# Triangular attention masks as identity matmuls into the score banks, in place of VectorE products

## What was changed

The mask becomes a bf16 tile of zeros and -1e9. Ahead of the scores of each round, TensorE multiplies the identity with it into the triangular parts of both groups' banks. These matmuls begin the accumulation (`start`) in the place of the first scores' matmul of a bank, the scores add to them, and the exponential turns the masked places to zero. VectorE's products and the semaphore for them go. Where neither step of a group has a triangle, its first score matmuls still begin the bank.

```diff
--- before.py
+++ after.py
@@ -62,8 +62,8 @@
     return [(0, 256, 2 * b + r)]
 
 
-def masked(g):
-    return any(step_of(s)[2] in (0, 1, 4) for s in (2 * g, 2 * g + 1))
+
+TRIANGLES = {0: (0, 256, 0), 1: (128, 128, 0), 4: (0, 128, 128)}
 
 
 def edge(g):
@@ -202,9 +202,6 @@
 
 XSLOT = [0, 1, 2, 0, 1, 2, 0, 1, 0, 1]
 XNEXT = {0: 3, 1: 4, 2: 5, 3: 6, 4: 7, 6: 8, 7: 9}
-MASKS = {}
-for _g in range(NC * GP):
-    MASKS[_g] = MASKS.get(_g - 1, 0) + masked(_g)
 NSLOT = NT + 3
 
 
@@ -239,8 +236,8 @@
         [r.reshape(NC, 128).T for r in rope], axis=1).astype(np.float32)), "cs_c").ap()
     ident_c = nc.inline_tensor(np.eye(128, dtype=np.float32), "ident_c").ap()
     ii, jj = np.indices((128, 128))
-    mask_c = nc.inline_tensor(np.concatenate(
-        [(ii >= jj), (ii <= jj)], axis=1).astype(np.float32), "mask_c").ap()
+    mask_c = nc.inline_tensor(np.where(np.concatenate(
+        [(ii >= jj), (ii <= jj)], axis=1), 0.0, KILL).astype(np.float32), "mask_c").ap()
     ceps_c = nc.inline_tensor(np.full((128, 1), 1e-5, np.float32), "ceps_c").ap()
 
     guards = []
@@ -309,7 +306,7 @@
     cn = enter(A, "cn", [128, 256])
     cst = [[enter(A, f"cst_{s}{i}", [128, 256], BF16) for s in ("hi", "lo")] for i in range(2)]
     rope_sb = [enter(A, f"rope{i}", [128, 256]) for i in range(2)]
-    mask = enter(A, "mask", [128, 256])
+    mask = enter(A, "mask", [128, 256], BF16)
     ones = enter(A, "ones", [128, 64], BF16)
     cs = enter(A, "cs", [128, 16])
     bcol = enter(A, "bcol", [128, 32])
@@ -422,7 +419,6 @@
     s_wlo = sem("weights_lo")
     s_turn = sem("wq_turned")
     s_bias = sem("bias_step")
-    s_mask = sem("probs_masked")
     s_p = sem("probs_split")
     s_cfree = sem("ctx_normed")
     s_clo = sem("ctx_lo_done")
@@ -514,11 +510,29 @@
                                   wfr[:, i * 128:(i + 1) * 128], ident[:])
             ins.then_inc(s_pj, 1)
 
-        def scores(g):
+        def triangles(g):
+
             if g >= 2:
                 e.wait_ge(s_exp, g - 1)
             else:
                 once(s_lo, NEARLY)
+            if g == 0:
+                e.wait_ge(s_init, 4)
+            started = False
+            for st in range(2):
+                r = step_of(2 * g + st)[2]
+                if r not in TRIANGLES:
+                    continue
+                c0, n, m0 = TRIANGLES[r]
+                for h in range(2):
+                    o = h * 512 + st * 256 + c0
+                    e.matmul(sps[g % 2][:, o:o + n], identh[:], mask[:, m0:m0 + n],
+                             start=(not started), stop=False, skip_group_check=True)
+                started = True
+
+        def scores(g):
+
+            begun = any(step_of(2 * g + st)[2] in TRIANGLES for st in range(2))
             for st in range(2):
                 c, b, r = step_of(2 * g + st)
                 qtile, qo = qslot(c, b // 2)
@@ -534,8 +548,9 @@
                                 sps[g % 2][:, h * 512 + st * 256 + p0:h * 512 + st * 256 + p0 + n],
                                 ktile[r0:r0 + 64, k0 + kx:k0 + kx + 128],
                                 qtile[r0:r0 + 64, q0 + qx:q0 + qx + n],
-                                start=(kx == 0 and qx == 0), stop=(kx == 512),
-                                tile_position=(r0, 0))
+                                start=(not begun and kx == 0 and qx == 0), stop=(kx == 512),
+                                tile_position=(r0, 0), skip_group_check=True)
+                        begun = True
             ins.then_inc(s_sc, 1)
 
         def weigh(g):
@@ -594,6 +609,9 @@
             elif kind == "wt":
                 transpose_wf(ev)
             elif kind == "S":
+                if ev[1] % 2 == 0:
+                    triangles(ev[1])
+                    triangles(ev[1] + 1)
                 scores(ev[1])
             elif kind == "PV":
                 weigh(ev[1])
@@ -772,8 +790,6 @@
                 if g >= NPB:
                     e.wait_ge(s_pv, 2 * g - 2 * NPB + 2)
                 e.wait_ge(s_exp, g + 1)
-                if masked(g):
-                    e.wait_ge(s_mask, MASKS[g])
                 ident_act(ph[g % NPB][:], pf[g % 2][:]).then_inc(s_phi, 1)
             elif kind == "C":
                 q = ev[1]
@@ -894,19 +910,6 @@
             e.wait_ge(s_wa, 8 * k + 8)
             e.tensor_tensor(s3(wfr[:]), s3(wfr[:]), spread_to(wfs[:, 16:32], 16),
                             op=ALU.mult).then_inc(s_wfd, 1)
-
-        def mask_probs(g):
-            e.wait_ge(s_exp, g + 1)
-            for st in range(2):
-                r = step_of(2 * g + st)[2]
-                if r not in (0, 1, 4):
-                    continue
-                c0, n, m0 = {0: (0, 256, 0), 1: (128, 128, 0), 4: (0, 128, 128)}[r]
-                p = pf[g % 2][:].rearrange("p (h q) -> p h q", h=2)[
-                    :, :, st * 256 + c0:st * 256 + c0 + n]
-                m = mask[:, m0:m0 + n].unsqueeze(1).broadcast_to([128, 2, n])
-                ins = e.tensor_tensor(p, p, m, op=ALU.mult)
-            ins.then_inc(s_mask, 1)
 
         def bias_residual(t):
             if t == 0:
@@ -1011,8 +1014,7 @@
                 if ev[1] == 0:
                     e.wait_ge(s_const, 48)
                     e.tensor_copy(identh[:], ident[:]).then_inc(s_init, 1)
-                if masked(ev[1]):
-                    mask_probs(ev[1])
+                    e.tensor_copy(mask[:], cn[:]).then_inc(s_init, 1)
             elif kind == "P":
                 g = ev[1]
                 if g >= NPB:
@@ -1153,7 +1155,7 @@
                 for h in range(2):
                     load_x(XNEXT[ev[1]], h)
             if ev == ("K", 0, 1):
-                for dst, src in ((ident, ident_c), (mask, mask_c), (killb, killb_in)):
+                for dst, src in ((ident, ident_c), (cn, mask_c), (killb, killb_in)):
                     e.dma_start(out=dst[:], in_=src).then_inc(s_const, 16)
                 load_rope(1)
                 load_wf(0)
```

## The program it belongs to

```python
scores = jnp.einsum('bcxhd,bcyhd->bhcxy', qc, k3)      # 256 queries against 768 keys
valid = (y >= xq) & (y <= xq + 2 * w) & (kpos >= 0) & (kpos < s)      # w = 256
scores = jnp.where(valid[None, None], scores, -jnp.inf)
probs = jax.nn.softmax(scores, axis=-1)
ctx = jnp.einsum('bhcxy,bcyhd->bcxhd', probs, v3).reshape(b, s, e)
attn = ctx @ Wo.T + bo
x = _layernorm(x + attn)
x = _layernorm(x + quantised(x) @ quantised(weight).T + bias)
```

## The kernel as it stood

| | |
|---|---|
| time, median of 3 runs | 1379.27 us (1376.28 to 1384.0) |
| the profiled execution's own time | 1377.11 us |
| its span, slowest core (core 3) | 1375.6 us (cores 1362.9 to 1375.6) |
| busy in the span: TensorE, VectorE, ScalarE | 1272.5, 836.8, 704.8 us |
| core 3, 100 to 1050 us: TensorE, VectorE, ScalarE busy | 877.23, 558.18, 505.54 us |
| core 3, 100 to 1050 us: mean granted TensorE clock | 0.96 |
| core 3, 750 to 950 us: TensorE busy, granted clock | 200.00 us, 1.00 |
| VectorE, the products with the mask (L908) | 90.6 us busy in 192 instructions |
| ScalarE, idle before its rounding to `ph` (L679), ended by L908 | 159.4 us, 51 times |

### Profiler output for the unedited kernel

The page is one execution under the profiler, slowest core; times in us unless marked ns, Lnnn a source line. Parts: engine busy times, 40 slices in busy tenths (PEclk is TensorE's granted clock), DMA queues, the critical chain, the costliest instruction groups (busy, mean ns, idle before and its releaser), DMA issues.

```text
span 1375.6 us, 29991 instructions; the slowest of 8 cores (1362.9 to 1375.6 us)
## 1 busy us (share of the span) xinstructions
PE 1272.5 (93%) x11672; PEld 800.4 (58%) x11672; DVE 836.8 (61%) x1282; ACT 704.8 (51%) x1062; POOL 0.2 (0%) x4
## 2 busy tenths in 40 slices
PE   6999998888999988989899999999986999999996
PEld 5576655566765556657555777765543444444442
DVE  5565565555556566555666545547667676766764
ACT  4554465445535554545466555557653444454454
POOL 0000000000000000000000000000000000000000
PEclk9999999999999999999999999999997999999999
DMA  9411111101100220102011000022642221221001
GB/s 274 134 36 44 25 47 50 44 20 29 44 25 25 58 55 24 40 9 60 24 38 41 9 13 9 13 71 90 176 138 82 77 77 60 79 77 47 16 31 46
DMA packets 69100, 77.67 MB, mean 56 GB/s; under 512 B 21600, under 2 KB 55648, under 8 KB 68704
## 3 DMA queue, kind: packets, MB, share of 16 engines
q1 hardware_dynamic: 68960, 75.75, 18.4%
HBM read 54.76 MB, written 20.97 MB: 55 GB/s over the span
## 4 chain that ended last, share of the span: by engine, by line
PE 56%; DVE 17%; ACT 10%; issue 8%; DMA 6%; SPq 2%; DVEq 1%; ACTq 0%
PE pv L560 10%; PE pj L487 8%; PE pj L488 8%; PE pj L489 8%; PE sps L533 5%; PE pj L502 4%; PE pj L503 4%; PE pj L504 4%; DMA wfr<-wf 4%; ACT ph L679 2%; DVE pf L908 1%; SPq L1174 1%; DVE z L978 1%; ACT ot L699 1%; DVE qs L944 1%
## 5 line engine op out<-in xcount | busy, mean ns | idle before, releaser
L679 ACT ACTIVATE ph<-pf 128x1024 bf16<-128x1024 f32 x160 | 163.1, 1052 | 160.4 <-DVE pf L908 159.4
L833 DVE TENSOR_TENSOR pl<-pf,ph 128x1024 bf16<-128x1024 f32 x160 | 190.4, 1222 | 48.5 <-ACT ph L679 46.5
L502 PE MATMUL pj<-wv_hi,xs 128*128 128x256 bf16 x608 | 169.7, 279 | 27.1 <-DVE vb L833 12.1
L767 ACT ACTIVATE pf<-sps,killb 128x1024 f32<-128x1024 f32 (+2 forms) x232 | 179.9, 845 | 6.1 <-PE sps L533 4.9
L503 PE MATMUL pj<-wv_lo,xs 128*128 128x256 bf16 x608 | 169.4, 279 | 0.0
L504 PE MATMUL pj<-wv_hi,xs 128*128 128x256 bf16 x608 | 169.2, 278 | 0.0
L487 PE MATMUL pj<-xs,wk_hi 128*128 128x512 bf16 (+1 forms) x320 | 121.8, 381 | 10.5 <-DVE xs L833 10.3
L533 PE MATMUL sps<-qt,kt 64*128 64x256 bf16 (+1 forms) x2304 | 120.8, 254 | 1.8 <-DVE kt L990 1.8
L488 PE MATMUL pj<-xs,wk_hi 128*128 128x512 bf16 (+1 forms) x320 | 121.5, 380 | 0.0
L489 PE MATMUL pj<-xs,wk_lo 128*128 128x512 bf16 (+1 forms) x320 | 121.2, 379 | 0.0
L533 PEld LDWEIGHTS sps<-qt,kt 64*128 64x128 bf16 x2304 | 92.1, 95 | 35.1 <-issue 27.1
(11 more groups left out here) (136 smaller groups left out, 2143.4 us busy)
## 6 DMA issues: line engine op xcount, KB each, us to landing
xst<-xt SPq DMA_DIRECT2D x20, 512.0 KB, 8.7
xr<-xq SPq DMA_DIRECT2D x16, 512.0 KB, 4.1
out<-ot SPq DMA_DIRECT2D x16, 512.0 KB, 2.6
raw<-wk SPq DMA_DIRECT2D x8, 512.0 KB, 4.4
raw<-wvt SPq DMA_DIRECT2D x8, 512.0 KB, 4.6
raw<-wq SPq DMA_DIRECT2D x8, 512.0 KB, 4.3
wfr<-wf SPq DMA_DIRECT2D x16, 256.0 KB, 3.3
ctx_scr_hi<-cst_hi SPq DMA_DIRECT2D x64, 64.0 KB, 1.6
```

The costliest lines, as they stand in the source:

```text
L502: e.matmul(bank[:, 0:256], x_hi, w_hi[:, w], start=(kc == 0), stop=False)
L679: return e.activation(dst, src, AF.Identity, bias=bias, scale=1.0)
L767: ins = e.activation(dst[:, :, p0:p0 + n], src[:, :, p0:p0 + n], AF.Exp, bias=killb[:, key:key + 1], scale=1.0)
L833: sub = lambda o, a, b: e.tensor_tensor(o, a, b, op=ALU.subtract)
```

## Expected

The prediction took TensorE to bound the attention stage. Removed idle time (-30), clock (-8), added matmuls (+28.7) and hiding in waits (-5) summed to about -14 us, giving 1365 us, range 1345 to 1387 us.

## On the chip

Faster: a run takes 1.4% less time than it did.

The changed kernel takes 1361.94 us (median, 1361.4 to 1365.63) against 1380.41 us before in the same comparison; the ratio is 0.9861 with a 95% interval of 0.9818 to 0.9904. The predicted 1365 us lies 3 us above that.

What follows compares the result with a forecast made beforehand.

Steps and rivals of the forecast that it cites:

- TensorE bounds the attention: Attention stage, core 3: TensorE is busy 877.23 us of the 950 between 100 and 1050 us.
- its idle time ends at VectorE: Attention before 1000 us: nearly all TensorE idle time ends with a VectorE subtraction, 23.2 us of it before the weighing.
- the sum: Whole kernel: -30 for idle time, -8 for the clock, +28.7 for matmuls, -5 for hiding, about -14 us.
- 30 us of waits removed: TensorE's waits in the attention: without VectorE's products and the detour, an estimated 30 us of idle time goes.
- 5 us of matmuls hidden in waits: Rounds that still wait for VectorE or the transfer: some 5 us of the new matmuls hides in the waiting.
- Some 18 waits, about 1.9 us each: Attention: removing products and detour is worth about 1.9 us at each of some 18 waits, less at shorter ones.
- The clock was set at 8 us: TensorE's granted clock, below 1 only in stretches with idle time: fewer gaps should give back 8 us more.
- The price of the matmuls: Added masking matmuls on TensorE, 128 of 256 columns and 256 of 128: 65,536 columns come to 28.7 us.
- the semaphore order asks for one exponential earlier, which is long done: Added masking matmuls: the semaphore order makes them wait for an earlier exponential, already finished; no time was put on it.
- The strongest way to the other side: Attention: 47 us of load-set waits stay, 28.7 us land on full TensorE, 10 us return: about 1398 us; slower 0.18.

## Afterwards

### Why the prediction was right, and which of its steps missed

The main cause: the matmuls cost TensorE most of their 28 us, and the products' removal gives back more, because after each of 15 waits for a load of the second weight matrix VectorE is late, and everything that it does between the load and its subtraction of the probabilities holds TensorE up. From the end of such a wait to the start of the subtraction it took 5.06 us before, on average, and takes 3.37 us now. As a share of the kernel before, the changed kernel takes 0.9861, a kernel with both ways of masking 1.0113 and one with neither 0.9703. On 1380 us the removal is thus worth 35 us with the matmuls in place, and the matmuls cost 16 us with the products in place and 22 us without them; the interval of the 1.0113 is 1.0006 to 1.022. The loads make the gain: with 15 of the 16 left out of both kernels, the change costs 16.4 us (1316.26 to 1332.67 us).

- That TensorE bounds the attention and that its idle time ends at VectorE: right. Its idle time between 100 and 990 us was 52.8 us, now it is 18.5. The 34.3 us compare with two terms of the sum together, 30 us of waits removed and 5 us of matmuls hidden in waits. How they divide depends on the order: with both ways of masking TensorE idles 49.0 us, so the matmuls hide 3.9 us and the removal takes 30.5; with neither it idles 31.0 us, so the removal takes 21.8 us and the matmuls fill 12.5 of what is left. VectorE waits as long for the loads as before (73.8 us, 72.2 before, means of the cores), but ScalarE rounds the probabilities meanwhile.
- "Some 18 waits, about 1.9 us each": the 15 waits for a load gained 1.69 us each. How this divides between the products themselves and the detour, ScalarE's rounding that had to come behind them, was not asked. With products kept in VectorE's queue, but nobody waiting for what they write, the time was 1.0037 of the kernel before: at most 24 of the removal's 35 us are the products' own time in VectorE's queue, the rest is the detour.
- The clock was set at 8 us and may have given somewhat more. On average a core spent 39.7 us at half of the full clock between 60 and 980 us before, always after gaps of TensorE, and spends 12.8 us now; 26.9 us fewer at half speed are worth at most 13.4 us of matmul time. Against them stand 5.5 us at half of the clock between 40 and 60 us, where the kernel before had none. The granted clock knows the two levels of 1.2 and 2.4 GHz in these records. The Trainium skill says the same under "TensorE: Matmul & The Clock Gate", "What's actually happening": two rates only, set by how busy the array has been.
- The price of the matmuls was 28.7 us for 65,536 columns: right. Where no load comes in and TensorE is never idle, the changed kernel takes 219.2 instead of 212.1 us for 16 of the attention's 64 blocks, 0.44 us each, or 28.3 us for all 64. There none of it hides. In the attention as a whole, with VectorE free of the products, they cost 16.3 us in the traced executions, so 12 us fell into waits that remain; the prediction had 5 us.
- The step that failed is "the semaphore order asks for one exponential earlier, which is long done", as the whole account of what the first matmuls wait for. That wait costs nothing, but the first triangle also needs the mask, and VectorE can cast it only when a late load of constants is in. TensorE stands 2.6 to 4.9 us, where it stood 1.8 us for the keys before, and the first scores begin at 53.1 instead of 49.3 us. The sum had no term for these 3.8 us, nor for the half clock behind them: the first 30 score matmuls then take 2.74 us on core 2 where they took 1.49.
- The strongest way to the other side, that the waits set by the load stay and the matmuls land on a full TensorE, was half true: the matmuls' price is full where TensorE has no gaps. It failed because the load holds VectorE alone; the old products carried that wait on to ScalarE and TensorE.

The sum was -14 us. The measurement is -17.3 us from the first median of 1379.27 us, -18.5 us in the same comparison, and -14.5 us in the mean spans of the two traced executions (the time from a core's first instruction to its last, averaged over the cores), where each term can be read. There the idle time gives -34.3 us (the sum had -35), the clock at most -13.4 (it had -8), the matmuls +28.3 (it had +28.7), and the start +3.8 and at most +2.7 for its half clock (it had nothing). That is about -13 us up to the last weighing matmul, where the traces show -12.6, and 1.9 us more lie behind it, in stages that the change does not touch; why is open. So the large terms were sized well, and it is luck that what was left out at the start and what was set too low for the clock nearly cancel.

### What to carry to other kernels

When one engine's queue sometimes stands for a load, work that stands in it between the load and a result that others need can cost its full time, however little the engine is busy overall; here VectorE was busy 61% of the span. Look at what comes right behind that wait in the timeline. Moving such work to the busiest engine can still pay, by what the queue loses less the price of the moved work, and here it stopped paying once the wait was gone, with a loss of 16.4 us. The loads themselves cost 71 us (1387.0 to 1316.26 us, with 15 of them left out), nearly four times the 18.5 us that moving the masks gained. When an engine gets a new operand, look for when its first use can have it.

### What the runs showed of the hardware

Eight matmuls of 128 columns, each with a weight load of its own, follow each other at 56 ns (0.45 us from the first of them at 1106.23 us to the next matmul at 1106.68 us, in the output projection of the kernel before). The triangle matmuls, with the identity as weights, follow each other at 56 ns with 128 columns and 109 ns with 256, so two and four of them make the 0.44 us that a block costs more: the short ones cost their columns and hardly more. "TensorE: Matmul & The Clock Gate" of the Trainium skill gives about 56 ns for single matmuls of 128 columns under "Back-to-back issue gap", and the trace agrees; the 81 ns that it has there for a stream of weight loads and matmuls of 128 columns is not what these traces show.

The step from matmuls over all 128 rows to the scores over 64 rows costs about 0.10 us once, and it was not paid twice. On core 3, between 700 and 950 us, the last projection matmul of 512 columns before the scores is followed by them after 312 ns in the kernel before, where the next projection matmul follows after 216 ns. Now the triangles follow after 216 ns, and the scores follow the last triangle of 128 columns after 152 ns, where another triangle follows after 56 ns. So the six triangle matmuls take 0.53 us up to the scores, and the whole block still costs only 0.44 us more than before.
